# Rows scattered into expert order instead of gathered, results scattered back to their tokens

**Trace summary.** One profiled execution on the slowest core, in us unless ns is written; L12 is line 12 of the kernel. 1 busy time (PEld: TensorE's weight loads), 2 busy tenths in 40 slices (PEclk: granted clock), 3 DMA queues, 4 the chain that ended last, 5 costly groups with the idle time before them and its releaser, 6 DMA issues.

```text
span 120.5 us, 2049 instructions
## 1 busy us (share of the span) xinstructions
PE 108.8 (90%) x588; PEld 85.5 (71%) x588; DVE 83.3 (69%) x285; ACT 61.9 (51%) x154; POOL 49.1 (41%) x64
## 2 busy tenths in 40 slices
PE   5689799996999999999999998699999987999960
PEld 5577578983999779886768554478888865574640
DVE  0879899988966856997889986833435220629982
ACT  0254769949955689437241125347768662130400
POOL 1449145999424422420000077677710000377600
PEclk9999999999999999999999999999999999999997
DMA  3899992000000000002029812113894111012114
GB/s 102 241 292 288 377 421 120 5 0 3 0 0 0 0 5 0 0 0 90 0 71 308 317 33 68 44 59 77 85 60 95 44 45 50 22 48 61 44 24 174
DMA packets 8075, 11.06 MB, mean 92 GB/s; under 512 B 1416, under 2 KB 5512, under 8 KB 8064
## 3 DMA queue, kind: packets, MB, share of 16 engines
q1 hardware_dynamic: 6464, 8.87, 21.7%
q0 software_dynamic: 736, 1.51, 8.2%
q10 hardware_dynamic: 864, 0.56, 1.7%
HBM read 9.14 MB, written 1.79 MB: 91 GB/s over the span
## 4 chain that ended last, share of the span: by engine, by line
issue 29%; PE 28%; POOL 18%; DMA 11%; DVE 6%; SPq 3%; ACT 2%; POOLq 1%
POOL hr L433 9%; PE bank L1062 6%; PE bank L1076 6%; DMA ex<-experts_in 6%; POOL ex_lo L418 4%; POOL yg L440 3%; DMA cx<-ctx_in 3%; PE bank L987 3%; PE bank L989 3%; PE bank L988 3%; DMA yg<-y_dram,pos_id 2%; POOL x L425 2%; PE bank L1074 2%; PE bank L1226 1%; ACT n L833 1%
## 5 line engine op out<-in xcount | busy, mean ns | idle before, releaser
L433 POOL DMA_INDIRECT hr<-xf_dram,row_id x15 | 14.5, 964 | 19.6 <-DVE row_id L683 15.4
L925 ACT ACTIVATE hid<-bank 128x512 f32<-128x512 f32 (+1 forms) x17 | 9.6, 571 | 19.8 <-PE bank L989 13.6
L412 POOL TENSOR_TENSOR rstd<-ve,mhalf 128x2 f32<-128x2 f32 x16 | 11.0, 693 | 18.7 <-DVE ve L502 18.4
L1226 PE MATMUL bank<-hid,ex 128*128 128x512 f32 (+1 forms) x36 | 15.4, 549 | 0.3 <-DVE hid L724 0.3
L440 POOL DMA_INDIRECT yg<-y_dram,pos_id x8 | 7.6, 950 | 18.4 <-DMA y_dram<-ys 16.3
L724 DVE TENSOR_TENSOR hid<-hid,bank 128x512 f32<-128x512 f32 (+1 forms) x17 | 10.9, 652 | 5.5 <-PE bank L989 3.7
L987 PE MATMUL bank<-xfT_hi,ex_hi 128*128 128x512 f32 x32 | 14.4, 451 | 0.0
L706 DVE TENSOR_TENSOR bhid<-bhid,bank 128x256 f32<-128x256 f32 x15 | 6.3, 421 | 9.3 <-ACT bhid L904 9.1
L989 PE MATMUL bank<-xfT_hi,ex_lo 128*128 128x512 f32 x32 | 12.6, 393 | 0.0
L988 PE MATMUL bank<-xfT_lo,ex_hi 128*128 128x512 f32 x32 | 12.5, 391 | 0.0
L418 POOL TENSOR_TENSOR ex_lo<-ex,ex_hi 128x512 fp32r<-128x512 f32 x8 | 10.0, 1270 | 5.6 <-ACT ex_hi L822 5.6
(11 more groups left out here) (146 smaller groups left out, 247.8 us busy)
## 6 DMA issues: line engine op xcount, KB each, us to landing
ex<-experts_in SPq DMA_DIRECT2D x4, 768.0 KB, 9.2
pall<-p_dram SPq DMA_DIRECT2D x8, 256.0 KB, 4.8
x<-x_in SPq DMA_DIRECT2D x4, 128.0 KB, 3.0
cx<-ctx_in SPq DMA_DIRECT2D x4, 128.0 KB, 3.6
w<-w_in SPq DMA_DIRECT2D x2, 256.0 KB, 4.2
y_dram<-kv SPq DMA_DIRECT2D x8, 64.0 KB, 2.4
y_dram<-ys SPq DMA_DIRECT2D x7, 64.0 KB, 1.5
wa<-wa_in SPq DMA_DIRECT2D x1, 256.0 KB, 3.7
```

What stands on the lines that cost most here:

```text
L412: pool.tensor_tensor(rstd[:, norm, tok(b)], ve[:, norm, tok(b)], mhalf[:, :], ALU.pow).then_inc(rstd_done[norm], 1)
L433: pool.indirect_dma_start(gathered(j), None, xf_dram[:, :], bass.IndirectOffsetOnAxis(row_id[:, j:j + 1], 0)).then_inc(ld_chunk[j // CHUNK ...
L1226: mm = pe.matmul(y_bank(v, i)[:, tokens], ex[:, v, cut], hid[:, u % HID_SLOTS, tokens], start=(c == 0), stop=(c == ECH - 1))
```

**Timings so far.**

| | us |
|---|---|
| median of 3 runs (range) | 122.42 (122.26 to 123.65) |
| profiled execution, its span | 122.23, 120.5 |
| TensorE (PE) busy | 108.8 (90%) |
| VectorE (DVE) / ScalarE (ACT) / GpSimd (POOL) busy | 83.3 / 61.9 / 49.1 |
| PE busy in 0 to 10, 10 to 20, 20 to 30 us | 7.40, 8.78, 8.98 |
| PE busy in 30 to 70 us | 39.96 |
| PE busy in 70 to 80, 80 to 90, 90 to 100, 100 to 110, 110 to 120.5 us | 8.32, 10.00, 9.54, 9.43, 6.41 |
| store of a block's rows (64 KB), issue to landing | 1.5 to 2.4 |

**Computes.**

```python
x = x + tanh(g_xattn) * xattn(layernorm(x), ctx)       # emb, q/k/v, AFT, two norms, relu feed forward
# second layer, on layernorm(x):
scores = einsum('btd,ed->bte', x, gate_w)
topk_scores, topk_idx = top_k(scores, 2)
topk_probs = softmax(topk_scores)
total_probs = sum(one_hot(topk_idx, E) * topk_probs[..., None], axis=-2)
h12 = einsum('btd,ehd->bteh', x, w12)
hidden = silu(h12[..., :H]) * h12[..., H:]
expert_out = einsum('bteh,edh->bted', hidden, w3)
y = sum(total_probs[..., None] * expert_out, axis=-2)
x = x + tanh(g_ffn) * y
```

**Change tried.** Each normalized row of the sorted half is written twice to SBUF, each copy with two more columns: the weight of that choice, and the number of the place where its result belongs. Eight indirect DMAs scatter the rows (128 at a time) to their sorted places in DRAM, which an earlier copy has filled with zeros and spare places. Eight plain DMAs load the sorted rows, two blocks each. ScalarE multiplies a block's result by its weight while it copies it out of PSUM, 15 indirect DMAs scatter the results to their tokens' places, and one DMA brings all of them back. The inverse by matmuls and the row numbers are gone. The list of steps is another one throughout; three of the eight low splits of the weights now stand behind the eight scatters on GpSimd, and all eight ahead of the scatters of the results.

```diff
-WEIGHTS_AT = {"band": 4, "exp": 10, "ew": 11, "gate low": 34, "order": 67, "rank": 144, "inverse": 152, "owners": 167}
-HI_AT = [23, 35, 38, 39, 53, 57, 58, 59]
-LO_AT = [32, 37, 46, 47, 48, 77, 78, 82]
-IN_AT = [112, 120, 126, 127, 142, 143, 147, 148, 155, 156, 166, 247, 255, 257, 276, 277]
-OUT_AT = [131, 136, 146, 150, 161, 162, 163, 246, 249, 253, 259, 260, 266, 267, 280, 281]
-GATHER_AT = [133, 149, 151, 153, 198, 199, 202, 205, 206, 220, 221, 229, 250, 251, 258]
-CHUNK_AT = [165, 170, 175, 186, 197, 207, 222, 227]
-Y_GATHER_AT = [261, 264, 265, 268, 269, 270, 279, 282]
-ROWS_AT = [271, 278]
+WEIGHTS_AT = {"band": 4, "exp": 10, "ew": 12, "gate low": 60, "order": 61, "rank": 153, "owners": 177}
+HI_AT = [17, 24, 39, 40, 42, 55, 66, 89]
+LO_AT = [28, 56, 72, 79, 80, 149, 172, 173]
+IN_AT = [117, 123, 124, 147, 150, 159, 160, 161, 164, 165, 180, 276, 277, 278, 284, 287]
+OUT_AT = [128, 131, 156, 158, 166, 174, 175, 178, 179, 184, 270, 283, 288, 289, 290, 291]
+SPREAD_AT = [137, 139, 140, 141, 143, 144, 145, 146]
+LOAD_AT = [152, 169, 171, 210, 211, 213, 229, 236]
+BACK_AT = [196, 197, 199, 209, 220, 221, 222, 226, 245, 263, 264, 265, 266, 292, 293]
+CHUNK_AT = [183, 185, 190, 208, 224, 231, 240, 252]
+ROWS_AT = [281]
...
+            sp.dma_start(xg_dram.rearrange("(p j) d -> p (j d)", p=P), blank_in.rearrange("(p j) d -> p (j d)", p=P))               .then_inc(blank_out, 16)
+
+            def load_chunk(c):
+
+                js = chunk(c)
+                sp.wait_ge(spread_out, 16 * 2 * HT)
+                sp.dma_start(gathered(c), xg_dram[P * js.start:P * js.stop, :].rearrange("(j p) d -> p j d", p=P)) \
+                  .then_inc(ld_chunk[c], 16)
...
+                if step == "rows summed":
+                    sp.wait_ge(y_out, 16 * NB)
+                    sp.dma_start(yg[:, :, :], y_dram[0:2 * HALF, :].rearrange("(p i) d -> p i d", p=P)).then_inc(ld_yg, 16)
+                    sp.wait_ge(rows_done, 1)
...
+            def spread(t, k):
+
+                pool.wait_ge(blank_out, 16)
+                pool.wait_ge(ids_done, 1)
+                pool.wait_ge(xf_done, TPB * B)
+                pool.wait_ge(again_done, HT)
+                pool.wait_ge(pw_done, 4)
                 pool.wait_ge(pos_done, 1)
+                pool.indirect_dma_start(xg_dram[:, :], bass.IndirectOffsetOnAxis(pos_id[:, k, t:t + 1], 0),
+                                        xfs[:, t, k, :], None).then_inc(spread_out, 16)
+
+            def back(j):
+
+                pool.wait_ge(ys_done, j + 1)
+                pool.indirect_dma_start(y_dram[:, :],
+                                        bass.IndirectOffsetOnAxis(gathered_row(j)[:, D + 1:D + 2].bitcast(U32), 0),
+                                        expert_rows(j), None).then_inc(y_out, 16)
...
+            def add_rows():
+
+                dve.wait_ge(ld_yg, 16)
+                own = x[:, HT:TILES, :]
+                dve.tensor_tensor(own, own, yg[:, 0:HT, :], ALU.add).then_inc(first_done, 1)
+                dve.wait_ge(first_done, 1)
+                dve.tensor_tensor(own, own, yg[:, HT:2 * HT, :], ALU.add).then_inc(rows_done, 1)
...
-                copy(expert_rows(u), bank[BLOCK_Y_BANK][:, 0:D]).then_inc(ys_done, 1)
+                act.activation(expert_rows(u), bank[BLOCK_Y_BANK][:, 0:D], ACT.Copy,
+                               scale=gathered_row(u)[:, D:D + 1]).then_inc(ys_done, 1)
...
+                if step == "xf again" and i >= DENSE:
+                    normalize(3, i, lambda k: xfs[:, TPB * (i - DENSE) + k, 1, 0:D], lambda k: x[:, TPB * i + k, :], again_done)
...
-            def inverse():
-
-                pe.wait_ge(marks_done, 1)
-                for k in range(2):
-                    pe.wait_ge(slot_done, k + 1)
-                    for t in range(HT):
-                        mm = pe.matmul(bank[RANK_BANK][:, T:T + 2 * NB], at_slot[:, k, t, :],
-                                       marks[:, HT * k + t, :, :].rearrange("p a j -> p (a j)"),
-                                       start=(k == 0 and t == 0), stop=(k == 1 and t == HT - 1))
-                mm.then_inc(inverse_ready, 1)
```

More of the change, by code:

```diff
@@ L61 @@
 CHUNKS = -(-NB // CHUNK)
+ROW = D + 2
 STEP_AT = {
[L67 to L93, removed]
@@ L94 @@
-    "top 2": (128, 139),
-    "route": (130, 160),
-    "probs transposed": (137,),
-}
-WEIGHTS_AT = {"band": 4, "exp": 10, "ew": 11, "gate low": 34, "order": 67, "rank": 144, "inverse": 152, "owners": 167}
-HI_AT = [23, 35, 38, 39, 53, 57, 58, 59]
-LO_AT = [32, 37, 46, 47, 48, 77, 78, 82]
-IN_AT = [112, 120, 126, 127, 142, 143, 147, 148, 155, 156, 166, 247, 255, 257, 276, 277]
-HID_AT = [119, 122, 132, 135, 140, 141, 145, 154, 159, 164, 168, 252, 254, 256, 273, 274]
-OUT_AT = [131, 136, 146, 150, 161, 162, 163, 246, 249, 253, 259, 260, 266, 267, 280, 281]
@@ L106 @@
-SUM_AT = [157, 158, 169, 248, 262, 263, 272, 283]
-GATHER_AT = [133, 149, 151, 153, 198, 199, 202, 205, 206, 220, 221, 229, 250, 251, 258]
-CHUNK_AT = [165, 170, 175, 186, 197, 207, 222, 227]
[L109 to L112, removed]
@@ L113 @@
-Y_GATHER_AT = [261, 264, 265, 268, 269, 270, 279, 282]
-ROWS_AT = [271, 278]
+    "x stats": (0, 1, 8, 20),
+    "emb transposed": (2, 3, 26, 27),
+    "emb": (5, 6, 21, 23),
+    "keys and values": (7, 9, 29, 31),
+    "key maximum": (11, 15, 37, 38),
+    "query": (13, 18, 46, 47),
+    "ek and ekv transposed": (14, 32, 48, 49),
+    "emb + bo": (16, 35, 36, 54),
+    "ekv": (19, 25, 44, 45),
+    "aft": (22, 41, 62, 65),
+    "xf again": (30, 132, 133, 134),
+    "attention": (33, 57, 76, 83),
@@ new lines @@
+    "y": (34, 52, 70, 74),
+    "z1 stats": (43, 59, 81, 85),
+    "x + beta": (50, 51, 53, 75),
+    "n1": (58, 64, 82, 87),
+    "a": (63, 67, 86, 91),
+    "feed forward 0": (68, 73, 92, 94),
+    "a + b2": (69, 71, 90, 105),
+    "feed forward 1": (77, 78, 95, 96),
+    "feed forward 2": (84, 88, 103, 109),
+    "z2 stats": (93, 98, 108, 114),
+    "z2 times gamma": (97, 100, 110, 118),
+    "x1": (99, 101, 113, 120),
+    "xf": (102, 104, 116, 122),
+    "xf transposed": (106, 107, 125, 129),
@@ new lines @@
+    "xf low": (111, 112, 142, 203),
+    "scores": (119, 136),
+    "top 2": (126, 135),
+    "route": (127, 138),
+    "probs transposed": (148,),
+}
+WEIGHTS_AT = {"band": 4, "exp": 10, "ew": 12, "gate low": 60, "order": 61, "rank": 153, "owners": 177}
+HI_AT = [17, 24, 39, 40, 42, 55, 66, 89]
+LO_AT = [28, 56, 72, 79, 80, 149, 172, 173]
+IN_AT = [117, 123, 124, 147, 150, 159, 160, 161, 164, 165, 180, 276, 277, 278, 284, 287]
+HID_AT = [115, 121, 130, 151, 154, 155, 157, 162, 170, 181, 182, 273, 274, 275, 280, 282]
@@ new lines @@
+OUT_AT = [128, 131, 156, 158, 166, 174, 175, 178, 179, 184, 270, 283, 288, 289, 290, 291]
+SUM_AT = [163, 167, 168, 176, 271, 279, 285, 286]
+SPREAD_AT = [137, 139, 140, 141, 143, 144, 145, 146]
+LOAD_AT = [152, 169, 171, 210, 211, 213, 229, 236]
+BACK_AT = [196, 197, 199, 209, 220, 221, 222, 226, 245, 263, 264, 265, 266, 292, 293]
+CHUNK_AT = [183, 185, 190, 208, 224, 231, 240, 252]
+BLOCK_IN_AT = [186, 187, 192, 200, 204, 214, 218, 227, 232, 238, 242, 247, 253, 257, 260]
+BLOCK_HID_AT = [188, 189, 193, 198, 205, 212, 217, 225, 233, 237, 243, 248, 251, 256, 261]
@@ L115 @@
+BLOCK_T_AT = [191, 194, 201, 207, 215, 219, 230, 234, 239, 244, 249, 254, 258, 262, 268]
+BLOCK_OUT_AT = [195, 202, 206, 216, 223, 228, 235, 241, 246, 250, 255, 259, 267, 269, 272]
+ROWS_AT = [281]
 HID_SLOTS = 4
@@ L127, in steps @@
     for name, ats in (("weights high", HI_AT), ("weights low", LO_AT), ("unit in", IN_AT), ("hidden", HID_AT),
-                      ("unit out", OUT_AT), ("expert sum", SUM_AT), ("gather", GATHER_AT), ("chunk", CHUNK_AT),
+                      ("unit out", OUT_AT), ("expert sum", SUM_AT), ("spread", SPREAD_AT), ("load", LOAD_AT), ("chunk", CHUNK_AT),
                       ("block in", BLOCK_IN_AT), ("block hidden", BLOCK_HID_AT), ("block transposed", BLOCK_T_AT),
                       ("block out", BLOCK_OUT_AT),
-                      ("y gather", Y_GATHER_AT), ("rows summed", ROWS_AT)):
+                      ("back", BACK_AT), ("rows summed", ROWS_AT)):
         timed += [(at, name, i) for i, at in enumerate(ats)]
@@ L150 @@
 N_COLS = C_IOTA + E
-G_SLOT, G_STEP = 0, P
+G_STEP = 0
 G_BLOCK = G_STEP + HT
 G_TOKEN = G_BLOCK + NB
-N_GRID = G_TOKEN + 2 * HT * 2
+N_GRID = G_TOKEN + 2 * HT
 R_GAMMA, R_BETA, N_ROWS = 0, 1, 2
@@ L161, with build @@
 EXPERT_COLS = 2 * EH + ECH * D
-def build(nc, x_in, ctx_in, ident_in, cols_in, rows_in, pos_in, wa_in, w1_in, w2_in, gate_in, experts_in, grid_in, out):
+def build(nc, x_in, ctx_in, ident_in, cols_in, rows_in, pos_in, wa_in, w1_in, w2_in, gate_in, experts_in, grid_in, blank_in, out):
     with ExitStack() as stack:
@@ L211, in build @@
         hr = sb("hr", [P, B, HCH, T])
-        xf = sb("xf", [P, B, TPB, D])
+        xf = sb("xf", [P, DENSE, TPB, D])
+        xfs = sb("xfs", [P, HT, 2, ROW])
```

(89 more changed lines are left out.)

16 lines of the change are left out of this document (removed).

**Effect.** Change in run time: -0.4%.

The changed kernel takes 121.65 us (median of 22 runs, 121.01 to 122.41) where the kernel before takes 122.25 us (median of 22, measured beside it). The ratio is 0.996 with a 95% interval of 0.9946 to 0.9974: faster by 0.4%, some 0.5 us (0.6 us between the medians), where 1.6 us (120.8 us) had been forecast. The profiled execution of the changed kernel took 121.36 us, its span is 119.6 us; it is 0.3 us faster than the median of its kernel, while the profiled execution of the kernel before (122.23 us) lies at its median.

The account below looks back on a forecast made before the run. The prediction took TensorE to bound the kernel, busy 108.8 of 120.5 us. From 122.4 us it took 0.9 us early and 0.7 us at the end, nothing in the middle: 120.8 us, range 118.2 to 123.6.

Parts of the forecast that it names:

- the middle: Between the early stage and the end: added stall of 0.5 us against 0.6 us of removed matmuls, so nothing.
- a new stall: TensorE before the first chunk: some 2.2 us of stall after the change, against 1.7 us before.
- the matmuls that fall away: TensorE's matmuls that invert the order are removed, about 0.6 us of its stream.
- the gain at the end: Last expert sum: second-choice rows would no longer land late and push it back, gaining about 0.7 us.
- the early gain: First normalization: early weight splits that delay it move back, gaining up to 0.9 us.
- hold a dense unit's input: Three low splits behind the scatters on GpSimd, 1.27 us each, hold the eleventh unit input; part of the 2.2 us stall.
- The first chunk's way: From positions to first chunk: eight scatters, landing and about 2 us of load take 14.5 us, against 8.7 us before.
- The way to the slow side: Ahead of the first chunk: scatters landing later than gathers stall TensorE 4 to 5 us, 125.0 us; slower by over 2%: 0.13.

**Why the prediction was too fast.**

The forecast was 120.8 us: 0.9 us won early, 0.7 us at the end, nothing in the middle, where a new stall was set against the old waits for chunks and the matmuls that fall away. Measured were 121.65 us against 122.25, a ratio of 0.996 (0.9946 to 0.9974). The two profiled executions differ by 1.0 us: 0.6 us won early, 0.2 at the end and 0.2 in the middle. The step that failed is the gain at the end, 0.7 us in the sum and 0.2 in the traces; the early gain was put 0.3 us too high. That the middle came out near nothing was luck: a loss of 1.6 us ahead of the blocks met a gain of 1.8 us in and behind them, and neither of these had been forecast.

**The main cause.** Most of what the change won was eaten by a longer stall of TensorE ahead of the first block: from the first dense unit to the first block it took 1.6 us more than before, dense outputs that were moved there not counted (TensorE's waits there are 2.4 us, 0.9 before). About 1.0 us of it comes from the three low splits of the weights that now run back to back on GpSimd behind the scatters. A VectorE addition with both operands in SBUF (accumulator and weighed expert result) that began 0.4 us after the first of these splits took 3.92 us instead of 0.69 and ended only after the third. The hidden product, and then the first chunk's low part, waited behind it. The prediction had the three splits hold a dense unit's input, as a part of the stall; what they do to VectorE it had not priced. Two separate edits show it. With the splits moved ahead of the scatters the addition took 0.69 us and the ratio fell to 0.9873 (0.9819 to 0.9928), about 120.7 us for a kernel before of 122.25. With the splits left there and that one sum moved behind the first blocks the ratio was 0.9897 (0.9847 to 0.9947). In both traces the stage was 0.9 to 1.0 us shorter.

The Trainium skill says, on the page "SBUF — State Buffer", section "Who interferes with whom", that a VectorE instruction with two SBUF inputs contends with a GpSimd instruction that reads SBUF, whichever starts first holding the shared port while the other blocks. The trace agrees: the addition was blocked until the splits were over, all three of them, while VectorE's products with one operand in PSUM took 0.29 us beside the splits of the kernel before and no longer than without them:

```profile
21.89 3.74 POOL L418 TENSOR_TENSOR ex_lo<-ex,ex_hi 128x512 fp32r<-128x512 f32 x3
23.07 0.29 DVE L555 TENSOR_TENSOR y<-y,bank 128x128 f32<-128x128 f32 x1
```

**The first chunk's way: right in its length, and the stall by luck.** The prediction laid eight scatters, landing and load end to end and got 14.5 us from the positions to the first chunk; 14.6 us were measured. Its 2 us for the load came from stores of 64 KB, while a load has 130 KB; from its issue to the first transpose 2.15 us passed. It forecast 2.2 us of stall, and 2.4 us were measured, but of other parts. TensorE had 13.2 us of work in that time and not 12.3, so that it waited 1.4 us up to the chunk; the other 1.05 us came behind it, from the blocked addition. That the chain's length is paid for was shown by scattering only half of the rows, with the splits out of the way: the ratio fell to 0.9721 (0.9668 to 0.9773), and the stage shortened by a further 1.4 us.

**What the middle was compared with: wrong.** The prediction set those 2.2 us against the 1.7 us that TensorE waited for chunks before. Only 0.9 us of them lay ahead of the first block, which begins at 75.97 us; the other 0.75 us was the third chunk's, inside the blocks:

```profile
75.76 0.44 PE L1148 MATMUL bank<-ident,hr 128*128 128x128 f32 x2 [0.68 <-DMA hr<-xf_dram,row_id]
75.97 0.49 PE L1164 MATMUL bank<-ex_hi,xg_hi 128*128 x1
...
78.37 0.44 PE L1148 MATMUL bank<-ident,hr 128*128 128x128 f32 x2 [0.75 <-DMA hr<-xf_dram,row_id]
```

The inverse's matmuls, counted at 0.6 us, freed less: they cover 0.2 us between their first start and the next unit's. So "middle: nothing" should have read a loss ahead of the blocks and a gain in them.

**The blocks: not forecast.** They became 2.2 us shorter (a dense output that was moved among them not counted), and 0.4 us of that came back behind them as waits. TensorE's waits among the blocks fell from 1.8 to 0.25 us: that of 0.75 us for the third chunk went, since the loads are issued from 74.63 us on and this chunk is needed at 81.0 us only, and those at the last block outputs shrank. One dense output moved in front of the last block output in the kernel before gave nothing (0.9995, 0.9977 to 1.0012), so that move alone is not it. Which of the remaining moves in order make up the rest is open.

**The tail: the step that failed.** The prediction took the last row additions of the kernel before, 1.14 us that began 0.34 us late for a landing DMA, to push the last expert sum back by 0.7 us. Taking away the second choice's gathers and additions altogether left the time where it was (ratio 0.9994, 0.9967 to 1.0021): VectorE then waits 1.12 us for the last matmuls. Nearly all of the work stood in time that VectorE had free; counted from the end of the matmuls the sum began 0.3 us earlier without it, and in the changed kernel the sum ends 0.2 us sooner after them than before. To see it, the start of the sum should have been set against the moment its matmuls end, not against the work in front of it; in the kernel before they end at 116.74 us:

```profile
114.77 1.97 PE L1226 MATMUL bank<-hid,ex 128*128 128x256 f32 x8 [0.33 <-DVE hid L724]
116.68 0.41 DVE L733 TENSOR_TENSOR pall<-pall,bank 128x256 f32<-128x256 f32 x1
```

**The early stage: 0.6 us instead of 0.9.** The prediction took TensorE's two waits for the first normalization, 0.9 us, to go once early weight splits no longer delayed it. They went, but the new order put two high splits on ScalarE ahead of copies that TensorE needs, and these splits wait for the first expert weights to land; TensorE waits 0.81 us for it. With those two splits back behind the copies the wait was 0.25 us and the ratio 0.992 (0.9892 to 0.9948), which points the same way but does not settle the size. The gain also differs from run to run: in three profiled executions with the old early order the first dense unit began at 48.94 to 49.05 us, in four with the new one at 48.21, 48.34, 48.56 and 49.85.

**The way to the slow side.** The prediction's rival was scatters that land later, with 4 to 5 us of stall instead of 2.2 and 125.0 us; by its own terms that adds up to 122.6 to 123.6 us. The scatters did not land late: 1.3 us passed from the end of the last one to the issue of the load that waits for them, where 1.6 us had been allowed.

**What to carry to other kernels.**

When work is moved on GpSimd, look up what VectorE does in that stretch: here an addition of two SBUF operands beside a run of three GpSimd subtractions cost the whole run (3.92 us instead of 0.69), and the queue behind it turned this into 1.0 us of stall of TensorE, while products with a PSUM operand passed. It depends on what GpSimd does: beside the eight scatters an addition of this kind took 0.69 us three times (at 67.93, 69.25 and 71.78 us). A wait in the profile is a stage's wait: before a new stall is set against an old one, split the old total by stage. And work that stands directly before the end is worth only what is left after asking what the next instruction would have waited for without it.

**What the runs showed of the hardware.**

The addition was not let in between two GpSimd instructions: it began at 73.70 us and took 3.92 us, while three splits of 1.25 us each ran from 73.32 to 77.07. In the same trace a small VectorE operation on two SBUF operands (128x2, 0.16 us in the median) that began at 24.41 us, beside a single split, took 0.38 us and ended with that split at 24.8 us.

In the changed order the first dense unit follows the moment at which ScalarE gets the first expert weights. In four profiled executions that keep this order it began the first high split at 14.59, 16.09, 14.46 and 14.80 us, and the first dense unit followed at 48.34, 49.85, 48.21 and 48.56 us, each 33.8 us later. The landing of one DMA, which differed by 1.6 us between runs, moved the first dense unit by as much.

A scatter of 128 rows of 520 bytes costs GpSimd what a gather of 128 rows of 512 bytes costs (0.96 and 0.95 us, 0.30 between).
